# A four-batch post-norm decoder layer on one core: new order tables for all engines, 48 places for small constant products instead of 20

### Which function is being tuned?

```python
# attention: 16 heads of 16
q, k, v = x @ w_q.T, x @ w_k.T, x @ w_v.T
p = softmax(einsum('bqhd,bkhd->bhqk', q, k) / 4)
x = layernorm(x + einsum('bhqk,bkhd->bqhd', p, v).reshape(B, S, D) @ w_o.T)
# int8-style expert, one per batch: fside (256 x 256) and ctx (256 x 128)
h = smooth_quant_linear(x, fside); gate, up = split(h, 2)
x = layernorm(x + smooth_quant_linear(silu(gate) * up, ctx))
#   smooth_quant_linear: s = sqrt(amax|x| / amax|w|) per column, rows of x/s and w*s
#   rounded to 255 levels, product, times the two row scales
# feed-forward, H = 1024
hidden = fwht(silu(x @ W1.T) * (x @ W3.T))      # Walsh-Hadamard transform
x = layernorm(x + hidden @ W2.T)
```

### What does the change do?

The tables hold other ticks; the program, the transfers and the buffers stay. "warm" has 48 entries instead of 20. On TensorE the first turned score now comes after eleven scores instead of nine, and the ticks run to 236 instead of 208 because of the added entries. On SyncE the column loads (1.5 MB) go behind the second placing of maxima, and the fourth chunk's placing, a scratch write and a side load go ahead of the first. All engines' tables are touched; the lines below are the core of it, first those of before, then those of after.

```diff
-            "proj": (51, 111, 127, 162),
...
-            "turn1": (59, 118, 136, 167),
...
-            "up": (88, 134, 159, 182),
...
-            "down": (114, 151, 176, 197),
...
-            "turn2": (123, 158, 185, 204),
...
-            "gate": ((126, 129, 133, 137), (161, 163, 165, 168), (188, 190, 192, 194)),
...
-            "up_lin": ((139, 142, 145, 148), (170, 173, 175, 178), (196, 198, 200, 203)),
-            "hidden": ((97, 100, 103, 105), (122, 124, 126, 128), (139, 141, 143, 144)),
...
-            "down_lin": ((152, 154, 155, 156), (181, 183, 184, 186), (205, 206, 207, 208)),
...
-            "score": (3, 6, 8, 10, 12, 15, 18, 21, 25, 29, 33, 35, 39, 43, 47, 50, 54, 57, 60, 64, 67, 70, 73, 78, 81, 83, 86, 89, 98, 103, 116, 119),
-            "turned": (26, 28, 30, 32, 36, 38, 41, 44, 49, 52, 55, 58, 61, 63, 65, 69, 74, 77, 79, 84, 90, 102, 107, 110, 115, 117, 120, 122, 131, 135, 143, 146),
-            "warm": (16, 17, 19, 20, 22, 23, 27, 37, 45, 48, 75, 93, 96, 160, 169, 179, 189, 199, 201, 202),
...
-            "max": (2, 3, 5, 6, 8, 9, 10, 11, 13, 15, 17, 20, 22, 25, 27, 29, 31, 33, 35, 37, 39, 41, 45, 47, 50, 51, 52, 58, 63, 72, 76, 79),
-            "exp": (12, 13, 14, 15, 18, 19, 21, 22, 23, 24, 26, 28, 29, 30, 32, 34, 36, 38, 41, 44, 52, 57, 60, 63, 66, 68, 69, 71, 80, 86, 88, 91),
-            "turn": (13, 24, 40, 53, 68, 82, 97, 125),
-            "shift_copy": (10, 11, 20, 25, 35, 43, 56, 73),
-            "shift_place": (9, 13, 20, 24, 30, 33, 35, 37),
-            "pv": (31, 34, 42, 46, 56, 62, 66, 72, 80, 87, 108, 113, 121, 132, 144, 150),
-            "merge": (16, 19, 24, 26, 32, 36, 38, 43, 49, 53, 71, 75, 83, 88, 102, 106),
...
-            "maxima": (12, 14),
-            "qk": (0, 1, 4, 5, 9, 14),
-            "v": (2, 7, 11),
-            "hi_term": (3, 4, 6, 8, 16, 17),
-            "lo_term": (0, 1, 4, 7, 18, 21),
-            "v_copy": (2, 5, 7, 9),
...
-            "hi_place": (0, 2, 5, 11, 16, 21, 27, 31),
-            "lo_place": (1, 3, 4, 8, 17, 22, 28, 29),
-            "chunk_write": (6, 12, 18, 19),
-            "cols_load": (7,),
-            "rows_load": (10,),
-            "side_load": (14, 15, 36, 38),
...
-            "w2_fold": (91, 92, 94, 95, 100, 101, 105, 106),
...
+            "proj": (63, 118, 136, 178),
...
+            "turn1": (71, 126, 143, 184),
...
+            "up": (92, 142, 171, 208),
...
+            "down": (122, 165, 192, 226),
...
+            "turn2": (131, 173, 202, 235),
...
+            "gate": ((135, 138, 141, 144), (175, 177, 179, 182), (207, 210, 213, 216)),
...
+            "up_lin": ((146, 149, 153, 156), (185, 188, 191, 194), (219, 222, 225, 228)),
+            "hidden": ((95, 98, 101, 104), (120, 122, 124, 127), (139, 140, 141, 143)),
...
+            "down_lin": ((160, 167, 168, 169), (198, 200, 201, 204), (231, 233, 234, 236)),
...
+            "score": (5, 8, 10, 14, 17, 19, 23, 27, 31, 33, 34, 37, 40, 43, 46, 47, 54, 56, 59, 62, 67, 70, 74, 77, 79, 88, 97, 102, 108, 123, 127, 132),
+            "turned": (35, 38, 41, 44, 48, 50, 52, 53, 58, 61, 64, 66, 68, 72, 75, 78, 82, 84, 87, 96, 109, 115, 117, 121, 124, 128, 130, 134, 150, 157, 170, 174),
+            "warm": (3, 11, 12, 13, 15, 20, 21, 22, 24, 25, 28, 29, 30, 36, 39, 60, 93, 98, 99, 100, 101, 103, 107, 151, 152, 159, 163, 164, 166, 181, 187, 190, 195, 196, 197, 199, 205, 209, 211, 212, 215, 218, 221, 223, 227, 229, 230, 232),
...
+            "max": (2, 3, 4, 6, 7, 8, 10, 11, 12, 14, 16, 17, 18, 20, 21, 22, 27, 29, 31, 33, 36, 38, 40, 41, 48, 50, 56, 60, 70, 75, 79, 85),
+            "exp": (14, 15, 16, 17, 19, 20, 21, 23, 24, 25, 26, 28, 30, 32, 34, 36, 38, 39, 43, 51, 55, 58, 62, 65, 67, 68, 70, 72, 86, 97, 100, 102),
+            "turn": (18, 32, 45, 51, 73, 81, 114, 140),
+            "shift_copy": (9, 13, 18, 22, 33, 37, 63, 81),
+            "shift_place": (10, 16, 20, 24, 29, 33, 36, 37),
+            "pv": (42, 49, 55, 57, 65, 69, 76, 83, 86, 110, 120, 125, 129, 145, 172, 176),
+            "merge": (19, 23, 28, 30, 35, 37, 44, 47, 51, 65, 74, 77, 86, 93, 110, 113),
...
+            "maxima": (25, 26),
+            "qk": (0, 1, 4, 7, 16, 26),
+            "v": (2, 6, 9),
+            "hi_term": (3, 5, 8, 10, 11, 12),
+            "lo_term": (0, 1, 5, 9, 13, 15),
+            "v_copy": (1, 4, 6, 7),
...
+            "hi_place": (0, 3, 5, 6, 18, 22, 27, 31),
+            "lo_place": (1, 2, 4, 7, 19, 21, 28, 30),
+            "chunk_write": (8, 13, 14, 15),
+            "cols_load": (17,),
+            "rows_load": (12,),
+            "side_load": (9, 11, 35, 38),
...
+            "w2_fold": (90, 91, 94, 95, 104, 105, 112, 113),
...
```

More of the change, by code:

```diff
@@ L220, in postln_decoder_layer @@
         CHAIN = {
-            "proj": (51, 111, 127, 162),
-            "stat1": (30, 73, 87, 115),
-            "pow1": (4, 28, 35, 50),
-            "apply1": (27, 67, 81, 107),
-            "turn1": (59, 118, 136, 167),
[L226 to L238, removed]
-            "up": (88, 134, 159, 182),
[L240 to L256, removed]
@@ L257, in postln_decoder_layer @@
-            "qcopy2": (65, 95, 115, 134),
-            "down": (114, 151, 176, 197),
[L259 to L263, removed]
-            "turn2": (123, 158, 185, 204),
-            "x2_hi": (72, 102, 125, 140),
-            "x2_lo": (84, 111, 133, 145),
+            "proj": (63, 118, 136, 178),
+            "stat1": (34, 72, 87, 115),
@@ new lines, in postln_decoder_layer @@
+            "pow1": (7, 27, 35, 50),
+            "apply1": (31, 66, 79, 108),
+            "turn1": (71, 126, 143, 184),
+            "amax1": (39, 78, 90, 121),
+            "root1": (11, 32, 36, 54),
+            "fact1": (42, 80, 92, 123),
+            "spread1": (80, 133, 148, 193),
+            "scale1": (45, 83, 97, 126),
+            "qscale1": (46, 84, 100, 129),
+            "wrow1": (85, 137, 155, 203),
+            "round1": (40, 74, 88, 120),
+            "xround1": (17, 33, 41, 60),
@@ new lines, in postln_decoder_layer @@
+            "quant1": (41, 75, 91, 123),
+            "wcopy1": (42, 76, 89, 122),
+            "qturn1": (89, 139, 161, 206),
+            "qcopy1": (44, 78, 98, 124),
+            "up": (92, 142, 171, 208),
+            "hid": (54, 89, 108, 133),
+            "hid_up": (55, 88, 111, 132),
+            "silu": (48, 82, 103, 128),
+            "act": (57, 91, 112, 134),
+            "turn_act": (106, 147, 180, 214),
+            "amax2": (61, 96, 116, 135),
+            "root2": (23, 38, 51, 62),
@@ new lines, in postln_decoder_layer @@
+            "fact2": (63, 99, 117, 136),
+            "spread2": (111, 154, 183, 217),
+            "scale2": (66, 102, 118, 137),
+            "qscale2": (67, 103, 119, 138),
+            "wrow2": (116, 158, 186, 220),
+            "round2": (59, 92, 111, 131),
+            "xround2": (26, 43, 52, 63),
+            "quant2": (61, 94, 114, 134),
+            "wcopy2": (60, 93, 113, 132),
+            "qturn2": (119, 162, 189, 224),
+            "qcopy2": (64, 96, 116, 135),
+            "down": (122, 165, 192, 226),
@@ L267, in postln_decoder_layer @@
+            "pre": (73, 105, 125, 142),
+            "pre_add": (28, 45, 56, 67),
+            "stat2": (76, 106, 128, 144),
+            "pow2": (30, 46, 59, 69),
+            "apply2": (69, 99, 119, 139),
+            "turn2": (131, 173, 202, 235),
+            "x2_hi": (71, 101, 121, 140),
+            "x2_lo": (82, 109, 130, 145),
         }
         FFN = {
-            "gate": ((126, 129, 133, 137), (161, 163, 165, 168), (188, 190, 192, 194)),
-            "gate_copy": ((74, 78, 82, 84), (105, 106, 108, 109), (126, 128, 129, 133)),
@@ L271, in postln_decoder_layer @@
-            "gate_silu": ((85,), (110,), ()),
-            "up_lin": ((139, 142, 145, 148), (170, 173, 175, 178), (196, 198, 200, 203)),
-            "hidden": ((97, 100, 103, 105), (122, 124, 126, 128), (139, 141, 143, 144)),
-            "split_hi": ((87, 89, 94, 96), (112, 116, 118, 121), (135, 136, 137, 139)),
-            "split_lo": ((39, 40, 44, 45), (54, 55, 57, 59), (64, 66, 68, 69)),
-            "down_lin": ((152, 154, 155, 156), (181, 183, 184, 186), (205, 206, 207, 208)),
-            "residual": ((110,), (134,), (146,)),
@@ L278, in postln_decoder_layer @@
-            "pow3": ((49,), (61,), (70,)),
-            "apply3": ((103,), (127,), (141,)),
+            "gate": ((135, 138, 141, 144), (175, 177, 179, 182), (207, 210, 213, 216)),
+            "gate_copy": ((73, 77, 80, 83), (104, 106, 107, 109), (125, 127, 129, 130)),
+            "gate_silu": ((84,), (110,), ()),
+            "up_lin": ((146, 149, 153, 156), (185, 188, 191, 194), (219, 222, 225, 228)),
+            "hidden": ((95, 98, 101, 104), (120, 122, 124, 127), (139, 140, 141, 143)),
+            "split_hi": ((85, 87, 90, 95), (112, 115, 117, 118), (133, 136, 137, 138)),
@@ L280, in postln_decoder_layer @@
+            "split_lo": ((39, 40, 42, 44), (53, 55, 57, 58), (64, 65, 66, 68)),
```

(42 more changed lines are left out.)

### What does the profiler show before the change?

The page is one execution under the profiler, slowest core; times in us unless marked ns, Lnnn a source line. Parts: engine busy times, 40 slices in busy tenths (PEclk is TensorE's granted clock), DMA queues, the critical chain, the costliest instruction groups (busy, mean ns, idle before and its releaser), DMA issues.

```text
span 238.7 us, 4233 instructions
## 1 busy us (share of the span) xinstructions
PE 209.4 (88%) x1616; PEld 170.5 (71%) x1616; DVE 138.8 (58%) x313; ACT 123.1 (52%) x187; POOL 81.4 (34%) x100
## 2 busy tenths in 40 slices
PE   7797888889998848897979999989899998999992
PEld 7797776455664534565748888888888886899992
DVE  0733567875448884587596368564666551523534
ACT  4961120555227728569585888845577335332420
POOL 3040000010017998945251225830438221841001
PEclk9997999655589995597979999999999999999999
DMA  6379999996486942020200001101000010000101
GB/s 204 125 133 128 130 348 160 287 226 228 113 208 218 142 95 78 19 88 5 69 0 7 4 0 37 32 0 48 0 3 0 0 48 0 0 3 0 44 3 44
DMA packets 15748, 19.54 MB, mean 82 GB/s; under 512 B 1648, under 2 KB 12400, under 8 KB 15728
## 3 DMA queue, kind: packets, MB, share of 16 engines
q1 hardware_dynamic: 15184, 18.75, 33.8%
q10 hardware_dynamic: 544, 0.52, 0.7%
HBM read 12.71 MB, written 3.15 MB: 66 GB/s over the span
## 4 chain that ended last, share of the span: by engine, by line
PE 61%; DMA 11%; ACT 10%; DVE 8%; SPq 5%; issue 2%; POOL 1%; POOLq 0%; DVEq 0%; ACTq 0%
PE ffn_ps L1057 15%; PE pv_ps L1147 8%; PE ffn_ps L1188 7%; PE turned_ps L1098 7%; SPq L377 5%; DMA stack<-shift_rows 5%; ACT probs L670 4%; DMA stack<-terms 4%; PE mlp_ps L1220 3%; PE mlp_ps L1172 3%; PE score_ps L1098 3%; PE turned_ps L1057 2%; PE score_ps L1188 2%; PE pv_ps L1132 2%; PE mlp_ps L1167 2%
## 5 line engine op out<-in xcount | busy, mean ns | idle before, releaser
L670 ACT ACTIVATE probs<-turned_ps 128x1024 f32<-128x1024 f32 x32 | 32.8, 1024 | 31.5 <-PE turned_ps L1098 31.3
L906 DVE TENSOR_REDUCE shift<-score_ps 128x4 f32<-128x1024 f32 x32 | 38.9, 1216 | 13.1 <-PE score_ps L1098 12.9
L1057 PE MATMUL ffn_ps<-x2t_hi,w_hi 128*128 128x256 f32 x100 | 30.4, 304 | 4.9 <-ACT gate L753 1.8
L1057 PE MATMUL ffn_ps<-x2t_lo,w_hi 128*128 128x256 f32 x100 | 27.9, 279 | 0.0
L1057 PE MATMUL ffn_ps<-x2t_hi,w_lo 128*128 128x256 f32 x100 | 27.9, 279 | 0.0
L488 POOL TENSOR_TENSOR rstd<-vareps,minus_half 128x2 f32<-128x2 f32 (+1 forms) x13 | 8.8, 675 | 51.3 <-DVE vareps L851 35.7
L1098 PE MATMUL turned_ps<-stack 52*128 52x256 f32 x128 | 19.0, 383 | 7.7 <-ACT probs L670 4.1
L1057 PEld LDWEIGHTS ffn_ps<-x2t_hi,w_hi 128*128 128x128 f32 x100 | 18.8, 188 | 8.8 <-ACT gate L753 3.3
L553 POOL TENSOR_TENSOR o_pair<-o_turn,o_rec 128x128 f32<-128x128 f32 x16 | 6.3, 401 | 52.5 <-DVE o_rec L917 52.5
L1147 PE MATMUL pv_ps<-probs,v_ext 128*32 128x256 f32 x256 | 23.2, 494 | 0.7 <-ACT probs L670 0.7
L1098 PEld LDWEIGHTS turned_ps<-stack 52*128 52x128 f32 x128 | 12.2, 233 | 14.5 <-ACT probs L670 8.7
(11 more groups left out here) (167 smaller groups left out, 538.5 us busy)
## 6 DMA issues: line engine op xcount, KB each, us to landing
stack<-terms SPq DMA_DIRECT2D x16, 128.0 KB, 6.1
qk_scratch<-terms SPq DMA_DIRECT2D x4, 512.0 KB, 5.3
stack<-qk_scratch SPq DMA_DIRECT2D x16, 128.0 KB, 4.2
w_raw<-in_w_gate_up SPq DMA_DIRECT2D x4, 512.0 KB, 3.7
stack<-terms SPq DMA_DIRECT2D x16, 64.0 KB, 4.9
side_t<-in_side_cols SPq DMA_DIRECT2D x1, 1024.0 KB, 7.4
x_tok<-in_x_rows SPq DMA_DIRECT2D x1, 1024.0 KB, 12.4
side_sb<-in_side_rows SPq DMA_DIRECT2D x4, 256.0 KB, 4.3
```

What stands on the lines that cost most here:

```text
L670: nc.scalar.activation(probs[:, n % RING], turned_ps[:].rearrange("p (i n) -> p i n", i=2), ACT.Exp, scale=SCALE).then_inc(exp_done, 1)
L906: nc.vector.tensor_reduce(out=shift[:, c % 2].rearrange("p t (i r) -> p i t r", r=ROW)[:, :, :, DATA + g], in_=score_ps[:].rearrange("p (h ...
L1057: last = nc.tensor.matmul(dst, w, m, start=(i == 0), stop=(i == n - 1))
```

### What were the times without the change?

| | before |
|---|---|
| time, median of 2 runs | 238.07 us (237.43 to 238.71) |
| profiled execution, its time | 240.49 us |
| profiled execution, its span | 238.7 us |
| busy TensorE products / weight loads | 209.4 us (88%) / 170.5 us (71%) |
| busy VectorE / ScalarE / GpSimd | 138.8 / 123.1 / 81.4 us |
| chain that ended last, share of TensorE | 61% |
| the same, DMA / ScalarE / VectorE / SyncE's queue | 11% / 10% / 8% / 5% |

### What was expected?

The kernel was taken to be bound by TensorE, busy for 88% of the span, and its granted clock. 238 - 6 (5 from fuller early slots, 1 from scores ahead) + 2.4 (late places) = 234 us, range 226 to 242.

### Did it help?

New time over old: 1.0253, so slower.

The new tables took 244.12 us (median of 11 runs, 243.74 to 244.67); the tables before, timed beside them, took 238.92 us (median of 10). The ratio is 1.0253 (interval 1.0225 to 1.0282): slower by 2.5%. Medians are of all runs and ratios of the fast runs alone (those within 1.5% of the fastest run of the same kernel), which here are 244.12 against 238.11 us, 6.0 us apart; the profiled execution of before, at 240.49 us, is not one of them. The forecast was 234 us with a range of 226 to 242.

A forecast was written before the change was run, and what follows sets the result against it.

The forecast's parts named there:

- Fuller early slots shorten the half clock: 5 us gained.: In attention, fuller early TensorE slots shorten the half-clock stretches; saving capped at about 10 us, half counted: 5 us.
- Two scores done ahead, 1 us gained.: Eleven scores instead of nine before the first turned score, which still starts at about 41 us: 1 us gained.
- The late places cost 2.4 us.: Of 18 new places among the late products most fit waits and handovers; four charged at 0.61 us: 2.4 us.
- The way to the other side, 243 us,: Clock falls as before or longer, late places all paid, early scores delay first exponentials: 243 us; slower by over 2%: 0.20.

### Why was the prediction wrong?

**The cause of the outcome.** The new tables are slower by the order of their steps more than by the number of their constant products. The kernel divides where ScalarE rounds the first batch's feed-forward input (x2t_hi), about 125 us in. From there to the end the order of before takes 112.4 us and the new one 115.8 us. With the new order up to that point and the old one behind it the stretch took 112.4 us and the kernel lost 1.1%; the other way round it took 115.7 us and the kernel lost 1.5%. Together they make up the measured 2.5%. With 18 of the 25 late places (two constant products each) taken out of the new tables the stretch was still 115.1 us, so 2.7 of the 3.4 us remain without them (1.3 us at the least, if a wait of 1.4 us that this edit brought in is counted in full). What costs the other part, some 2.6 us ahead of 125 us, stays open.

**Where the late order loses.** 2.3 of the 3.4 us are lost between the first and the second batch's feed-forward input (33.8 us before, 36.1 us after), and in the chain of the second batch. Its steps, in us behind the first x2t_hi:

| step of the second batch's chain | before | after |
|---|---|---|
| VectorE starts the product of the gated rows (L962) | 13.4 | 12.7 |
| TensorE transposes them | 13.9 | 14.8 |
| VectorE has the reciprocal of the column factors (L868) | 16.4 | 18.6 |
| TensorE starts to spread the column factors | 17.0 | 20.3 |
| VectorE starts the reciprocal of the row scales (L889) | 20.8 | 24.3 |
| ScalarE starts the rounded rows (L659) | 23.5 | 25.4 |
| TensorE transposes them | 24.5 | 26.8 |
| second x2t_hi | 33.8 | 36.1 |

The new order starts 0.7 us ahead and then loses at three steps. The gated rows are made at 138.59 us, and their transposes start on TensorE at 140.30 us, behind twelve feed-forward products. GpSimd has the column factors at 142.51 us, and VectorE takes them at 143.71 us, behind two other operations. Their reciprocal is made at 144.06 us, and TensorE starts to spread it at 145.83 us, behind constant products and twelve more feed-forward products:

```profile
138.16 0.43 DVE L962 TENSOR_TENSOR act_q<-act_q,mid 128x256 f32<-128x256 f32 x1 [0.26 <-ACT act_q L705]
...
140.30 0.38 PE L1167 MATMUL mlp_ps<-ident,act_q 128*128 128x128 f32 x2
...
141.96 0.55 POOL L488 TENSOR_TENSOR smooth<-ratio,half 128x1 f32<-128x1 f32 x1 [1.80 <-DVE ratio L861]
142.40 0.68 DVE L876 TENSOR_TENSOR scaled<-side_sb,mlp_ps 128x512 f32<-128x512 f32 x1
143.11 0.69 DVE L1002 TENSOR_TENSOR hidden<-ffn_ps,gate 128x512 f32<-128x512 f32 x1
143.43 1.16 PE L1132 MATMUL pv_ps<-ident 128*128 128x128 f32 x8
143.71 0.14 DVE L867 TENSOR_SCALAR smooth<-smooth 128x1 f32<-128x1 f32 x1
143.89 0.17 DVE L868 RECIPROCAL smooth<-smooth 128x1 f32<-128x1 f32 x1
144.34 0.36 PE L1057 MATMUL ffn_ps<-x2t_hi,w_hi 128*128 128x256 f32 x1
...
145.83 0.61 PE L1172 MATMUL mlp_ps<-ident,smooth 128*128 128x128 f32 x4
...
152.28 0.84 PE L1167 MATMUL mlp_ps<-ident_b,quant 128*128 128x128 bf16 x12
```

In the kernel before the same steps wait 0.1, 0.0 and 0.7 us (the last four of the group of twelve are the second batch's spreading, from 143.32 us):

```profile
139.75 0.43 DVE L962 TENSOR_TENSOR act_q<-act_q,mid 128x256 f32<-128x256 f32 x1
...
140.24 0.44 PE L1167 MATMUL mlp_ps<-ident,act_q 128*128 128x128 f32 x2
...
142.31 0.15 DVE L867 TENSOR_SCALAR smooth<-smooth 128x1 f32<-128x1 f32 x1 [0.66 <-POOL smooth L488]
142.44 1.50 PE L1172 MATMUL mlp_ps<-ident,smooth 128*128 128x128 f32 x12
142.50 0.17 DVE L868 RECIPROCAL smooth<-smooth 128x1 f32<-128x1 f32 x1
...
150.81 0.38 PE L1167 MATMUL mlp_ps<-ident_b,quant 128*128 128x128 bf16 x4
```

The three delays, 1.7, 1.2 and 1.8 us against 0.1, 0.0 and 0.7 us, are 3.9 us more; less the head start they account for most of the 3.5 us by which the chain is behind at the reciprocal of its row scales. Of these 3.5 us 1.2 us are won back up to the second x2t_hi. The transposes of the rounded rows wait only 0.7 us after and 0.4 us before. The splices show the same: transposes and spreading come at 14.7 and 20.2 us where the new late order follows the early one of before, and at 13.9 and 17.0 us the other way round. No run moved these steps alone, so that they make the loss is read from the traces and not tested. That a delay in this chain reaches the end was measured: with the late attention work moved forward, an exponential stood ahead of ScalarE's copy for the down product, the copy came 30.9 instead of 27.7 us behind the first x2t_hi, and the kernel's stretch grew by 3.3 us. That move took 249.85 us, so it says nothing on what a good one would give. The last 1.0 us of the 3.4 us falls behind the third batch's input (49.95 us from there to the end before, 50.94 us after) and was not followed.

**"Fuller early slots shorten the half clock: 5 us gained."** This is the term that failed with the largest size, and already its first half did. The new tables do not raise the clock: their unprofiled executions were granted 0.911 in the median, those of the kernel before 0.918. In 42:72 the trace on which the forecast rests had 0.60, but two others with the same early order had 0.94, and none with the new early order had more than 0.72. The forecast took the clock of one execution for that of the tables. Its second half failed too: where the trace of the new tables has the better clock (0.72 against 0.60 in 42:72), TensorE's busy time fell from 27.9 to 24.2 us, and the remainder went into waits for maxima and exponentials. A part of the idea was right: without the 13 places of constant products ahead of the first turned score the new kernel took 246.58 us, 2.5 us more. So those places are worth about 2.5 us, and the rest of the early order loses about 5 us.

**"Two scores done ahead, 1 us gained."** They were a loss at the start: the first exponential came at 43.55 us instead of 41.90 us. Nor did they matter to the end: with the turned scores put first it came at 40.79 us, and the kernel still took 244.48 us. Likewise a wait of 3.9 us at 74 us, mended, gave nothing (244.52 us).

**"The late places cost 2.4 us."** Cutting 18 of them from the new kernel gave 0.5 us in the median and 0.7 us in the stretch, with a new wait of 1.4 us of one place in it; so 0.7 to 2.1 us. The size was fair. The reason, that they fill the handovers of the gate and hidden loops, fits the trace of the new tables, which has no such wait left in 180:216. But the reverse run shows that the count says little: 18 more places in the order of before cost 8.2 us.

**The step that was not in the sum** is the late order itself, 3.4 us. The forecast read the tables behind 125 us for their constant products only. The second batch's steps had moved against the feed-forward products there, in a phase at full clock, where one can compare step by step. In the tables it is visible before any run: in the order of before the transposes of the gated rows stand ahead of all four groups of the first batch's up products and the spreading behind one of them; in the new order they stand behind one and behind three.

**The way to the other side, 243 us,** came within 1.1 us of the result, and that is luck for its larger parts. The late places were not all paid (at most 2.1 of 7.9 us), and the scores run ahead did delay the first exponentials but cost the end nothing. Its first part, a clock that falls as before or for longer, fits the executions.

**Open.** About 2.6 us are lost ahead of 125 us. Neither the scores run ahead nor the orders at 74 us make it. The lower clock is a candidate: with the early order of before the first x2t_hi came at 126.31 us in the trace with 0.60 in 42:72, and at 124.04 and 123.28 us in those with 0.94. But the new order's 125.51 to 128.50 us do not follow their own clock in 42:72 (0.72 in both of these traces). The new chain of waits shows 3.5 us of constant products on it between 102 and 108 us (0.45, 1.98, 0.64 and 0.45 us), which the chain before hasn't; no run took those out.

### What carries over to other kernels?

An order table is judged by the chain that ends last, and by what stands directly ahead of each of its steps on an engine that works through them in order; follow that chain from its start, as the step that looks late is often only the last to be late. The largest wait and the clock digit point elsewhere, and a clock read from one execution needs a second one: the same early order was granted 0.60 in one trace and 0.94 in two. The same number of filler products, 18, cost at most 2.1 us in one order and 8.2 us in another. Before weighing a reordering find a moment that all versions pass, and time the two parts apart: here one part repeated to 0.1 us, and a splice of two orders at that moment settled in two runs what three single edits hadn't.

### What did the runs show of the hardware?

Tiny VectorE instructions can take as long as the GpSimd instruction beside them. The scale of four columns (line 886) takes 0.17 or 0.28 us between 130 and 151 us in the kernel before, but in the new trace:

```profile
145.21 1.25 DVE L886 TENSOR_SCALAR qscale<-qmax 128x4 f32<-128x4 f32 x1
148.71 1.08 DVE L886 TENSOR_SCALAR qscale<-qmax 128x4 f32<-128x4 f32 x1
```
```profile
145.16 1.27 POOL L571 TENSOR_TENSOR hid_lo<-hidden,hid_hi 128x512 fp32r<-128x512 f32 x1 [1.40 <-ACT hid_hi L759]
...
148.49 1.27 POOL L571 TENSOR_TENSOR hid_lo<-hidden,hid_hi 128x512 fp32r<-128x512 f32 x1 [0.78 <-ACT hid_hi L759]
```

Both end 0.03 us behind the GpSimd subtraction that started shortly before them (146.46 and 146.43 us, 149.79 and 149.76 us). The first is of the third batch's chain and the second of the second batch's, some 0.8 to 1.1 us longer each. They follow the late order: 1.26 and 1.08 us where the new late order stands behind the early one of before, 0.17 and 0.28 us the other way round. The Trainium skill, page "SBUF — State Buffer", section "SBUF: two separate sides", says that VectorE (in a two-port mode, or with two SBUF inputs while GpSimd reads) and GpSimd share a pair of ports under an exclusive lock, that whichever starts first has it for its whole instruction, and that the other "fully blocks". The trace agrees in these two places. An order table thus decides such collisions too, though no run here moved one alone.

The granted clock of TensorE can fall in a phase that looks saturated. In the kernel with the attention tail moved forward TensorE waited 1.6 + 0.6 + 1.6 us around 157 to 168 us. With 25 late constant places the clock stayed at 1.00 in 168:174; with seven it was 0.57, near its lower level of 1.2 GHz (0.50), and in these two executions the stretch to the end took 1.9 us more (121.0 against 119.1 us).

The granted clock also differs between executions of one order: with the same instructions up to 125 us, 42:72 had 0.60 in one trace and 0.94 in two, with 184 TensorE records in it against 224 and 226, and the first x2t_hi came 2.3 and 3.0 us earlier in the latter two.
